# Tridiagonalization step: two small operations move to GpSimd, and a dot product is waited for earlier

**Profiler page.** The page is one execution under the profiler, slowest core; times in us unless marked ns, Lnnn a source line. Parts: engine busy times, 40 slices in busy tenths (PEclk is TensorE's granted clock), DMA queues, the critical chain, the costliest instruction groups (busy, mean ns, idle before and its releaser), DMA issues. The chain is left out here.

```text
span 9884.1 us, 260407 instructions
## 1 busy us (share of the span) xinstructions
PE 5849.1 (59%) x90610; PEld 4937.9 (50%) x90610; DVE 7581.4 (77%) x40554; ACT 3095.6 (31%) x12821; POOL 2727.5 (28%) x11514
## 2 busy tenths in 40 slices
PE   5888888888777777777666665500000010037866
PEld 5778877777777677666665555500000000024433
DVE  6777788888888888889889888868888889952022
ACT  2232233333333333333444444402223425410100
POOL 1222333332222222333333333311113426500000
PEclk5555555555555555555555555555555555568988
DMA  0000000000000000000000000000000000000000
GB/s 23 1 1 1 1 1 1 1 1 1 1 1 1 1 1 1 1 1 1 1 1 1 1 1 1 1 3 0 0 0 0 0 0 0 0 10 0 19 17 17
DMA packets 103480, 29.85 MB, mean 3 GB/s; under 512 B 81587, under 2 KB 99763, under 8 KB 102838
## 3 DMA queue, kind: packets, MB, share of 16 engines
q1 hardware_dynamic: 102838, 23.96, 1.1%
HBM read 17.31 MB, written 6.64 MB: 2 GB/s over the span
## 5 line engine op out<-in xcount | busy, mean ns | idle before, releaser
L507 PEld LDWEIGHTS banks<-xe,parts 128*128 128x128 bf16 x78336 | 2480.0, 107 | 239.1 <-DVE xe L227 217.0
L507 PE MATMUL banks<-xe,parts 128*128 128x3 bf16 x78336 | 2377.3, 167 | 177.9 <-DVE xe L227 161.3
L513 PE MATMUL banks<-dots,ones 128*128 128x1 f32 x2048 | 600.8, 363 | 889.7 <-DVE dots L149 889.7
L590 POOL TENSOR_TENSOR pivot_sn<-ident,sn 128x1 f32<-128x1 f32 x1024 | 197.4, 193 | 2922.0 <-DVE sn L270 2922.0
L513 PEld LDWEIGHTS banks<-dots,ones 128*128 128x128 f32 x2048 | 513.5, 311 | 977.2 <-DVE dots L149 977.2
L1448 PE MATMUL row<-ident,key 128*128 128x128 f32 x48 | 11.8, 428 | 1527.2 <-DVEq L1374 1527.2
L1448 PEld LDWEIGHTS row<-ident,key 128*128 128x128 f32 x48 | 9.4, 224 | 1531.8 <-DVEq L1374 1531.8
L428 ACT ACTIVATE etab<-sn 128x1 f32<-128x1 f32 x1024 | 207.6, 203 | 1777.0 <-DVE v L274 1777.0
L502 PE MATMUL banks<-dots,ones 128*128 128x1 f32 x2048 | 600.4, 362 | 248.7 <-POOL dots L624 156.5
L502 PEld LDWEIGHTS banks<-dots,ones 128*128 128x128 f32 x2048 | 512.9, 311 | 336.1 <-POOL dots L624 222.1
L528 PE MATMUL banks<-part_c,ones 128*128 128x96 f32 (+3 forms) x1856 | 647.3, 450 | 36.7 <-DVE part_c L235 27.9
(11 more groups left out here) (639 smaller groups left out, 15612.6 us busy)
## 6 DMA issues: line engine op xcount, KB each, us to landing
B<-in_adj_dram SPq DMA_DIRECT2D x2, 4096.0 KB, 13.8
B<-in_x_dram SPq DMA_DIRECT2D x8, 512.0 KB, 7.3
out_dram<-B SPq DMA_DIRECT2D x8, 512.0 KB, 6.4
colidx<-index_dram SPq DMA_DIRECT2D x1, 513.0 KB, 4.4
etab_all<-e_row SPq DMA_DIRECT2D x1, 512.5 KB, 3.8
tmp<-scr SPq DMA_DIRECT2D x1, 512.0 KB, 5.4
v_dram<-VW SPq DMA_DIRECT2D x16, 32.0 KB, 2.4
B<-v_dram SPq DMA_DIRECT2D x1, 512.0 KB, 4.1
```

Of the source, the lines that this page charges most:

```text
L507: last = nc.tensor.matmul(av[:, bo, 0:SPLIT], parts[:, k, bi, bo * P:(bo + 1) * P], xe[:, bi, :], start=(k == 0 and bi == kb), stop=(k == ...
L513: nc.tensor.matmul(f_ps, ones[:, :], dots[:, :], start=True, stop=True).then_inc(f_ready, 1)
```

**Starting point.**

- time, median of 3 runs: 9884.16 us (9877.98 to 9885.86)
- profiled execution, its own time: 9885.86 us
- span in the profile: 9884.1 us
- DVE busy: 7581.4 us (77%)
- PE busy / PEld busy: 5849.1 us (59%) / 4937.9 us (50%)
- ACT busy: 3095.6 us (31%)
- POOL busy: 2727.5 us (28%)

**Reference program.**

```python
def _L0_gnn_ref(features, A, W1, b1, W2, b2):
    deg = jnp.sum(A, axis=0) + jnp.sum(A, axis=1) - jnp.diagonal(A)
    d_inv_sqrt = jnp.where(deg > 0, jax.lax.rsqrt(deg), 0.0)
    L = jnp.diag(deg) - A
    L_norm = d_inv_sqrt[:, None] * L * d_inv_sqrt[None, :]      # 1024 x 1024, symmetric
    _, U = jnp.linalg.eigh(L_norm)
    agg = jnp.einsum('mn,bnd->bmd', U.T, features)              # 8 x 1024 x 128
    h = jax.nn.relu(agg @ W1 + b1)
    out = h @ W2 + b2
    return jnp.einsum('nm,bmd->bnd', U, out)

x = _layernorm(x + _L0_gnn_ref(x, adj, L0_gnn_W1, L0_gnn_b1, L0_gnn_W2, L0_gnn_b2), axis=-1)
x = _layernorm(x + _L1_gnn_ref(x, L1_gnn_W, adj, L1_gnn_bias), axis=-1)
```

**Change tried.** The store of w (`store_w`, one DVE operation) is done on GpSimd with two operations where n is 6 to 8, and stays on DVE for n up to 5. The product of the panel's row with a column of the identity (ACT line 465) moves from ACT to GpSimd in all steps. In steps with n up to 6, GpSimd forms `zc` without a wait for `ax`, and waits for `dots` before `u` instead of after `pivot_u`. DVE's wait for `minus_below` moves behind, to its reader.

```diff
--- before.py
+++ after.py
@@ -289,6 +289,8 @@
                                     return ch.done(STT(out=gs[:, :], in0=rec[:, 0:1], scalar=g, in1=half[:, :], op0=ALU.mult, op1=ALU.mult))
 
                                 def scale_xg(has):
+                                    if first and n > C_FIRST:
+                                        dve.wait_ge(below_ready, t + 1)
                                     ch.reach(has)
                                     return ch.done(TS(xg[:, B], minus_below[:, B], gs[:, 0:1], -4.0, ALU.mult, ALU.mult))
 
@@ -352,11 +354,9 @@
                                 else:
                                     split_rest(split_x())
                                     panel_products()
-                                    if not first:
-                                        store_w(t - 1, *((s, i - 1) if i else (s - 1, SEG - 1)))
-                                    dve.wait_ge(below_ready, t + 1)
                                     has_pair = from_root()
                                     if together(n, w):
+                                        dve.wait_ge(w_done, t + 1)
                                         correct()
                                         has_safe = safe_shift_of(has_pair)
                                         shift_of(has_pair)
@@ -401,7 +402,8 @@
                                     next_begun().then_inc(begun_x, 1)
                                     next_x().then_inc(x_new, 1)
                                 assert ch.n == step_ops[kb], (n, ch.n)
-                        store_w((pan + 1) * PW - 1, SEGS - 1, SEG - 1)
+                        if n <= C_FIRST:
+                            store_w((pan + 1) * PW - 1, SEGS - 1, SEG - 1)
                         dve.wait_ge(x_new, (pan + 1) * PW + 1)
                         dve.wait_ge(begun_x, (pan + 1) * PW + 1)
                         dve.wait_ge(gu_ready, (pan + 1) * PW)
@@ -455,14 +457,7 @@
                         for s in range(SEGS):
                             for i in range(SEG):
                                 t = pan * PW + (s * SEG + i)
-                                j = p * PW + (s * SEG + i)
-                                w = 2 * SEG * (s + 1)
                                 first = s == 0 and i == 0
-                                if t:
-                                    act.wait_ge(gu_ready, t)
-                                else:
-                                    act.wait_ge(v_stored, 2)
-                                nc.scalar.activation(part_c[:, w + 2:2 * w + 2], WVn[:, 0:w, kb], ACT.Identity, scale=ident[:, j:j + 1]).then_inc(row_ready, 1)
                                 act.wait_ge(x_new, t + 1)
                                 if n > C_FIRST:
                                     nc.scalar.activation(junk2[:, B], x[:, B], ACT.Square, accum_out=part[:, 1:2]).then_inc(norm_ready, 1)
@@ -529,7 +524,7 @@
 
                                 def all_sums():
                                     pe.wait_ge(norm_ready, t + 1)
-                                    pe.wait_ge(pivot_ready, t + 1)
+                                    pe.wait_ge(row_ready, t + 1)
                                     pe.wait_ge(cpart_ready, t + 1)
                                     nc.tensor.matmul(banks[:, 4, 0:2 * w + 2], ones[:, :], part_c[:, 0:2 * w + 2], start=True, stop=True).then_inc(sum_ready, 1)
 
@@ -569,6 +564,12 @@
             def _(pool):
                 G = nc.gpsimd
 
+                def store_w(t, B, n, s, i):
+                    pool.wait_ge(a_ready, t + 1)
+                    G.tensor_tensor(av_twice[:, B], vcol(B, s, i), minus_2a[:, 0:1].to_broadcast([P, n]), ALU.mult).then_inc(twice_ready, 1)
+                    pool.wait_ge(twice_ready, t + 1)
+                    G.tensor_tensor(wcol(B, s, i), av_twice[:, B], minus_gucol(B, s, i), ALU.subtract).then_inc(w_done, 1)
+
                 for kb in range(NB):
                     B = slice(kb, NB)
                     n = NB - kb
@@ -582,10 +583,23 @@
                                 j = p * PW + (s * SEG + i)
                                 first = s == 0 and i == 0
 
-                                pool.wait_ge(x_new, t + 1)
-                                if n > C_FIRST:
+                                def row_of_panel():
+                                    if t:
+                                        pool.wait_ge(gu_ready, t)
+                                    else:
+                                        pool.wait_ge(v_stored, 2)
+                                    G.tensor_tensor(part_c[:, w + 2:2 * w + 2], WVn[:, 0:w, kb], ident[:, j:j + 1].to_broadcast([P, w]), ALU.mult).then_inc(row_ready, 1)
+
+                                if n <= C_FIRST:
+                                    row_of_panel()
+                                    pool.wait_ge(x_new, t + 1)
+                                else:
+                                    pool.wait_ge(x_new, t + 1)
                                     G.tensor_tensor(part[:, 0:1], x[:, kb:kb + 1], ident[:, j:j + 1], ALU.mult).then_inc(pivot_ready, 1)
+                                    row_of_panel()
                                 G.tensor_tensor(minus_below[:, B], x[:, B], nmask[:, j, 0:n], ALU.mult).then_inc(below_ready, 1)
+                                if not first and n > C_FIRST:
+                                    store_w(t - 1, B, n, *((s, i - 1) if i else (s - 1, SEG - 1)))
                                 pool.wait_ge(sn_ready, t + 1)
                                 G.tensor_tensor(pivot_sn[:, :], ident[:, j:j + 1], sn[:, :], ALU.mult).then_inc(pivot_sn_ready, 1)
                                 if n > WHOLE_DOT:
@@ -613,17 +627,18 @@
                                 else:
                                     pool.wait_ge(column_ready, 3 * t + 1)
                                     G.tensor_tensor(scol[:, B], column[:, B], sn[:, 0:1].to_broadcast([P, n]), ALU.mult).then_inc(column_ready, 1)
-                                    pool.wait_ge(ax_ready, t + 1)
                                     G.tensor_tensor(zc[:, B], column[:, B], zero[:, 0:1].to_broadcast([P, n]), ALU.mult).then_inc(column_ready, 1)
                                     pool.wait_ge(column_ready, 3 * t + 2)
+                                    pool.wait_ge(dots_ready, t + 1)
                                     G.tensor_tensor(u[:, B], scol[:, B], ax[:, B], ALU.add).then_inc(u_ready, 1)
                                     pool.wait_ge(u_ready, t + 1)
-                                    G.tensor_tensor(pivot_u[:, :], u[:, kb:kb + 1], pivot_sn[:, :], ALU.mult).then_inc(pivot_u_ready, 1)
-                                    pool.wait_ge(pivot_u_ready, t + (2 * P * (NB - WHOLE_DOT) + 1))
-                                    pool.wait_ge(dots_ready, t + 1)
+                                    G.tensor_tensor(pivot_u[:, :], u[:, kb:kb + 1], pivot_sn[:, :], ALU.mult).then_inc(pivot_u_ready, 3)
+                                    pool.wait_ge(pivot_u_ready, 3 * t + 3)
                                     G.tensor_tensor(dots2[:, :], pivot_u[:, :], dots[:, :], ALU.add).then_inc(dots2_ready, 1)
                                 pool.wait_ge(tabled, 3 * t + 3)
                                 G.tensor_tensor(minus_gg[:, :], rec[:, 1:2], minus_g[:, :], ALU.mult).then_inc(gg_ready, 1)
+                        if n > C_FIRST:
+                            store_w((pan + 1) * PW - 1, B, n, SEGS - 1, SEG - 1)
                         pool.wait_ge(saved, (pan + 1) * (16 * SEGS))
                         pool.wait_ge(turned, pan + 1)
                         G.memset(VW[:, :, :], 0.0).then_inc(cleared, 1)
```

**Forecast.** The prediction took the last-ending wait in a serial round of small operations as the bound. Panel ends 4 us, wide steps -10 and the later second sum +30 made about 24 us more: 9908 us, range 9865 to 9940.

**Effect.** Run time went up by 0.65%.

| | before | after |
|---|---|---|
| time, median | 9885.01 us of 4 runs (9877.98 to 9889.81) | 9947.60 us of 4 runs (9940.14 to 9960.78) |
| profiled execution, its own time | 9885.86 us | 9950.39 us |
| span | 9884.1 us | 9948.6 us |
| DVE busy | 7581.4 us | 7586.2 us |
| ACT busy | 3095.6 us | 2752.8 us |

The ratio of the times is 1.0065, 95% interval 1.0048 to 1.0083: slower by about 63 us, where 24 us more were forecast, and beyond the range of 9865 to 9940 us.

A forecast was written before the change was run, and what follows sets the result against it.

The forecast's parts named there:

- the size of the second sum's delay: Some 470 root-waiting steps with n up to 5: 0.03 to 0.09 us added each, 14 to 42 us, 30 taken.
- Its first half: GpSimd, n up to 5: u, made to wait for dots, starts 0.1 to 0.15 us after dots ends, instead of 0.04.
- the later wait that was saved: GpSimd, n up to 5: one wait saved after u gives back 0.03 us per step.
- The forecast saving of 0.07 us in about 170 wide steps: Wide panels, n of 3 to 5: zc no longer behind ax releases gs 0.07 us sooner, about 10 us saved.
- the store: n of 6 to 8: taking the 0.22 us store of w off DVE only lengthens its idling for the root, saving nothing.
- The ends of the 12 panels: n of 6 to 8: the last store is two chained GpSimd operations instead of one, about 4 us in all.
- an earlier norm from ACT: n of 6 to 8: ACT without line 465 delivers its norm earlier than PE wants it.
- The strongest way to the other side: Norm sum not hanging on the second sum: 0.07 us of gs saved in nearly all 640 steps, about 9845 us.

**Why the prediction was wrong, and where it was right.**

**The names.** n is the number of live blocks of a step, w the panel columns in use. From DVE's dot product `dots`, GpSimd forms u, pivot_u and dots2 one after the other, and PE adds dots2 over the partitions: the second sum. zc is a small GpSimd product that DVE's scale factor gs waits for.

**The main cause.** In the steps with up to five live blocks, GpSimd's new order makes the second sum of a step 0.15 us later (median 0.93 us behind the dot product before, 1.08 after), and PE takes the norm sum of the next step, on which the root and DVE wait, only behind it. The new order alone, on the old kernel, took 9942.8 us against 9881.2, nearly the whole of the change's 63 us; the changed kernel with the old order put back took 9882.7 us, a ratio of 1.0002. In that last kernel 18.3 us are still lost with n up to 5 and 10.1 us won with n of 6 to 8, so its even time is in part a cancellation; the new order alone gives the cause by itself.

**What the 0.15 us are.** Mostly not the dependence on the dot product, but the form of the waits. The records of the trace show an instruction with one wait on board; a second wait stands ahead of it as an instruction of its own. In the changed kernel the wait for dots stands alone ahead of u, and so does the wait for u ahead of pivot_u, whose counter goes up by 3 instead of 1. Medians from the start of dots: u moved from about 0.12 to 0.23 us, pivot_u behind u from 0.275 to 0.34, dots2 behind pivot_u from 0.29 to 0.27. With the two waits of u named in the other order and the counter going up by 1, u started at 0.16, pivot_u 0.275 behind it, the second sum at 0.95, and the kernel took 9886.7 us. The Trainium skill, page "Perfetto Trace Analysis", section "Identifying Dependency Chains", says that instructions which wait on several engines may get EventSemaphore instructions put ahead of them that hold the further conditions. The traces agree for u, with one such record in each of its 768 steps, and here such an instruction that ends last costs about 0.065 us; pivot_u waits for u alone and has one too, in the kernels whose counter goes up by 3 and in no other.

**The step that failed: the size of the second sum's delay.** The prediction saw the chain from dots over the second sum to the norm sum and the root, and put 0.03 to 0.09 us per step on it, 30 us in all. Measured was 0.15 us. Its first half held: u was to start 0.1 to 0.15 us after dots ended, and started 0.145 after, 0.105 later than before; the later wait that was saved was to give back 0.03 us and gave 0.02. Missing from the sum was pivot_u, which came 0.065 us later behind u because its wait became an instruction of its own. That the estimate for u held was in part luck: it was read from a step with n = 3, in which zc starts 0.15 us behind scol, the GpSimd operation before it, in the kernel before and after alike, and so did not wait for ax. At 0.155 us, the growth of a narrow step with n up to 3, 470 steps make 73 us instead of 30, which is more than the 40 us between forecast and measured time; other terms made up the difference.

**The forecast saving of 0.07 us in about 170 wide steps hardly came.** zc was to release gs sooner. It did so with n = 5 and with n = 4 and w = 16 (gs from 0.19 to 0.13 us behind dots), but with n up to 3 gs stayed at 0.20 us: there zc comes right behind scol, which itself starts 0.27 us behind the corrected column, and not behind ax. Even with n = 5, the new order alone made the wide steps only 0.02 us shorter. Taking away one wait of an operation moves it only if that wait ended last.

**A cost that was not in the sum at all: the row product on GpSimd holds DVE.** With n = 4 and w of 48 and 64, and with n up to 3, this product of the panel's row with a column of the identity overlaps DVE's first small product, which with w = 64 then takes 0.31 us instead of 0.15 and ends when GpSimd does; with n = 5 and w = 64 it is DVE's norm operation that takes 0.29 instead of 0.17. With the row product on ACT for n up to 5 both were short again, and the reduction was 23 us shorter than in the changed kernel. With the GpSimd order put back and the row product left on GpSimd, it was the DVE operation before these, `xe`, that ran long (0.31 us instead of 0.23), and n up to 5 still lost 18.3 us. So 517 steps, not 470, became longer by 0.1 us or more; with the new order alone it was 398. The Trainium skill, page "SBUF — State Buffer", section "Who interferes with whom", states that a VectorE instruction with two inputs in SBUF contends with a GpSimd instruction that reads SBUF and that the later of the two is held for the whole of the other. This case's trace agrees: DVE's product started 0.03 us behind GpSimd's and ended 0.01 us behind it. It also holds GpSimd the other way: with n = 6 and w = 64 its 128x6 product for minus_below, 0.02 us behind a DVE product of 0.55 us, took 0.59 us instead of 0.20.

**Where n is 6 to 8, the prediction was right on the store and missed a gain beside it.** That the store of w on DVE sat in time spent waiting for the root holds: with n = 8 no median step changed by more than 0.005 us. The ends of the 12 panels cost 4.6 us, 4 had been said; in the three other kernels with the store on GpSimd they cost 2.8 to 7.0 us, so the close agreement is partly luck. But n = 7 and n = 6 gained 6.7 and 4.1 us, to which the prediction had given nothing. The prediction said that an earlier norm from ACT would come before PE wants it. With n = 7 and w = 64 the norm had been what PE waited for: its last part started 0.75 us behind ACT's product of u (`gu`) with the row product in front of it, and starts 0.30 us behind without. The norm sum comes 0.13 us sooner. And where DVE had two waits ahead of the reciprocal (minus_below and root), the time from the start of the root to the reciprocal fell from 0.365 to 0.295 us with one of them gone. The steps with n = 7 and w = 64 are 0.18 us shorter, those with n = 8 are held by PE and gain nothing. The shares of the row product and of the wait in this gain were not run apart; with the GpSimd order alone changed, n = 7 stayed as it was (+0.25 us in all).

**The strongest way to the other side** was that the norm sum does not hang on the second sum. It hangs on it: its median was 0.53 to 0.61 us behind the second sum in every variant with n up to 5, however late the second sum was.

In all: about 64 us from the GpSimd order (its value alone with n up to 5), 18 to 24 us from the row product holding DVE, 11 us gained with n of 6 and 7, which makes the 77.7 us of the reduction; some 13 us of it did not show in the profiled execution's whole time.

**To carry to other kernels.**

In a serial round of operations of 0.2 us, count the waits of each instruction, and name first the one that ends last, so that it rides on the instruction; look also at what a counter's step does to the form of the next wait. Before a small operation is moved to an engine with time to spare, look at what the other engines do in that very stretch: GpSimd beside a DVE operation with two inputs is not free, even where GpSimd idles for half of the step. And an edge that goes late into an in-order engine delays all that stands behind it there, also work of the next step that was ready.

**What the runs showed of the hardware.**

- A wait that stands alone ahead of an instruction and ends last costs about 0.065 us. Of two waits the one named first rode on the instruction; with an instruction whose own counter goes up by 3, even its single wait stood alone. Medians: u behind dots 0.227 us with it and 0.163 without, pivot_u behind u 0.34 and 0.275, and on DVE the reciprocal behind the root 0.365 with two waits and 0.295 with one.
- In 20 of the 640 steps with n up to 5 the changed kernel had pivot_u 0.63 us behind u instead of 0.34, at regular distances of steps (21, 21 and 53). The kernel before had none, the new order alone on it 7, and so had the changed kernel with the row product back on ACT. What it is was not tried; it makes 5 to 6 us.
- The reduction grew by 77.7 us and the span by 64.5. Most of the difference falls in one later stage of the same matmuls, which ran at another granted clock: between 8914 and 9000 us of the kernel before, the changed kernel's lag behind it fell from 78.7 to 68.2 us. The windows of that stage, before and then after (the same work, about 78 us later):

```profile
8914.00:8948.00 34.00, 27.55 (x102) 22.54 (x101) 12.14 (x51) 0.00 (x0) 0.00 (x0) 0.50 0.00 0
```

```profile
8992.00:9026.00 34.00, 21.54 (x137) 17.05 (x136) 15.74 (x69) 0.00 (x0) 0.00 (x0) 0.99 0.00 1
```

The columns are the window, its length, busy us and count of PE, PEld, DVE, ACT and POOL, the granted clock, and DMA. At 0.50, the level of 1.2 GHz, 102 matmuls fit into 34 us, at 0.99, that of 2.4 GHz, 137. In the kernel before PE was busy 40.5 of the 50 us from 8900 us on, at a granted clock of 0.51, and the clock rose at about 8949 us; in the kernel after it rose at about 8993 us, on the work that stands at 8915 us in the kernel before. Why it rose sooner there is not shown. Such a shift moved the whole time here by some 10 us, so for changes of this size the reduction's own length is the better measure of what the edit did there.
